# The last layer's output product: high and low token halves side by side as one stationary operand, results staged in the accumulator's dead tiles

### What is the reference?

```python
def _L3_cond_ref(x, y, weight, mask, bias):
    masked_w = weight * mask[None, :, :]             # (8, 256, 256)
    w_bot = jnp.einsum('bg,got->bot', y, masked_w)   # a 256x256 matrix for each sample
    return jnp.einsum('bnt,bot->bno', x, w_bot) + bias
...
x = x + _L3_cond_ref(x, cond_8, L3_cond_weight, L3_cond_mask, L3_cond_bias)
```

### What does the change do?

High and low tokens of a sample now lie side by side in `xg` (64 high, 64 low), so that a stationary operand has 128 columns, and each feature chunk takes two matmuls: this operand with the low and with the high part of the matrix. The output bank then has 128 rows: rows 0 to 63 hold the product of the high tokens, rows 64 to 127 that of the low tokens (the low x low term is now in it too). ScalarE copies the upper rows to `gel`, VectorE adds them to the lower rows, and GpSimd adds the bias afterwards, in place. The result is staged in `acc`, in the tile whose tokens were the source of the pair. In the last group (from pair 24 on) VectorE also splits the low tokens of tiles 13 to 15, and for odd pairs it adds the bias to the copied upper rows itself, before the sum. The splits of a tile are two instructions, one to a feature chunk. The loops of GpSimd and of the stores are written out.

```diff
@@ -1769,9 +1769,12 @@
     s_p = sem("s_p")
     s_bias3 = sem("s_bias3")
     s_o = sem("s_o")
-    s_out = [sem(f"s_out_{u}") for u in range(2)]
-    s_out_last = sem("s_out_last")
+    s_upper = sem("s_upper")
+    s_biased = sem("s_biased")
+    s_self = sem("s_self3")
+    s_out = sem("s_out")
     before_last = (NG - 1) * GB // 2
+    last_tiles = (NG - 1) * GB // BLK + 1
 
     def pair_of(g, p):
 
@@ -1783,24 +1786,34 @@
             ms = range(2 * p + 2, min(2 * p + 4, NBK))
         return 8 * g + p, 4 * g + p // 2, ms
 
-    def tokens(ap):
-        return ap.rearrange("p k (b t) -> p k b t", b=BLK)
+    xs = xg[:, :, :, :].rearrange("p u c t -> p u (c t)").rearrange(
+        "p u (k b h t) -> p u k b h t", k=KD, b=BLK, h=2)
 
     def tile_lo(eng, tile, u, done):
 
         eng.wait_ge(s_xhi, tile + 1)
-        eng.tensor_tensor(tokens(xg[:, u, KD:, :]), acc[:, ds(tile * BLK, BLK), :, :]
-                          .rearrange("p b k t -> p k b t"),
-                          tokens(xg[:, u, 0:KD, :].bitcast(F32)), ALU.subtract).then_inc(done, 1)
+        for k in range(KD):
+            m = eng.tensor_tensor(xs[:, u, k, :, 1, :], acc[:, ds(tile * BLK, BLK), k, :],
+                                  xs[:, u, k, :, 0, :].bitcast(F32), ALU.subtract)
+        m.then_inc(done, 1)
+
+    def by_self(pair):
+        return pair >= before_last and pair % 2 == 1
+
+    def bias_rows(rows):
+        return bias3_b[rows, :].unsqueeze(1).broadcast_to([TOK, 2, D])
+
+    def rows_of(pair):
+        return slice(pair % 2 * TOK, (pair % 2 + 1) * TOK)
 
     def staged(pair):
 
-        if isinstance(pair, int) and pair >= before_last:
-            at = (pair - before_last) * 2 * CH
-            ap = mem["parts"][0:TOK, at:at + 2 * CH].bitcast(F32)
-        else:
-            ap = gel[0:TOK, pair % 2, :]
+        t = pair // 2
+        ap = acc[rows_of(pair), t * BLK:(t + 1) * BLK, :, :].rearrange("p b k t -> p (b k t)")
         return ap.rearrange("p (b o) -> p b o", b=2)
+
+    def upper(pair):
+        return gel[TOK:, pair % 2, :].rearrange("p (b o) -> p b o", b=2)
 
     with nc.Block() as block:
         @block.tensor
@@ -1820,18 +1833,21 @@
                         wait(pe, s_blo, NBK * g)
                     if p % 2 == 0:
 
-                        pe.wait_ge(s_xlo if tile else s_xlo0, max(tile, 1))
+                        if 0 < tile < last_tiles:
+                            pe.wait_ge(s_xlo, tile)
+                        else:
+                            pe.wait_ge(s_xlo0, max(tile - last_tiles + 2, 1))
                     wait(pe, s_o, pair - 3)
                     for b in range(2):
-                        at = ((q % 2) * 2 + b) * TOK
+                        at = (q % 2) * 2 + b
                         w = [wbot(mem, g)[:, 2 * p + b, h, :] for h in range(2)]
                         if ms:
                             pe.wait_ge(s_blo, g * NBK + ms[b] - 3)
                         for k in range(KD):
-                            m = split3(mm, ps_o[q][0:TOK, b * D:(b + 1) * D],
-                                       xg[:, u, k, at:at + TOK], xg[:, u, KD + k, at:at + TOK],
-                                       w[0][:, k * D:(k + 1) * D], w[1][:, k * D:(k + 1) * D],
-                                       start=k == 0, stop=k == KD - 1)
+                            x = xs[:, u, k, at, :, :].rearrange("p h t -> p (h t)")
+                            for h in (1, 0):
+                                m = mm(ps_o[q][:, b * D:(b + 1) * D], x, w[h][:, k * D:(k + 1) * D],
+                                       start=k == 0 and h == 1, stop=k == KD - 1 and h == 0)
                             if b == 1 and k == KD - 1:
                                 m.then_inc(s_p, 1)
                             if ms:
@@ -1844,8 +1860,16 @@
         def _(se):
             def tile_hi(tile, u):
                 wait(se, s_p, 2 * tile - 2)
-                se.activation(tokens(xg[:, u, 0:KD, :]), acc[:, ds(tile * BLK, BLK), :, :]
-                              .rearrange("p b k t -> p k b t"), ACT.Copy).then_inc(s_xhi, 1)
+                for k in range(KD):
+                    m = se.activation(xs[:, u, k, :, 0, :], acc[:, ds(tile * BLK, BLK), k, :], ACT.Copy)
+                m.then_inc(s_xhi, 1)
+
+            def upper_out(pair):
+
+                se.wait_ge(s_p, pair + 1)
+                wait(se, s_o, pair - 1)
+                se.activation(upper(pair), ps_o[pair % 4][TOK:, :].rearrange("p (b o) -> p b o", b=2),
+                              ACT.Copy).then_inc(s_upper, 1)
 
             def hi(g, m, e):
                 se.wait_ge(s_b, (g - 1) * NBK + m + 1)
@@ -1855,21 +1879,38 @@
 
             for g in range(NG):
                 for p in range(GB // 2):
-                    _, tile, ms = pair_of(g, p)
+                    pair, tile, ms = pair_of(g, p)
                     if p == 0:
                         wait(se, s_p, 8 * g)
                     for m in ms:
                         hi(g + 1, m, m % 4)
                     if p % 2 == 0 and tile + 1 < NB // BLK:
                         tile_hi(tile + 1, (tile + 1) % 2)
+                    if pair > 0:
+                        upper_out(pair - 1)
+            upper_out(NB // 2 - 1)
 
         @block.gpsimd
         def _(pool):
 
-            tile_lo(pool, 1, 1, s_xlo)
-            with pool.Fori(1, NB // BLK // 2) as i:
-                for u in range(2):
-                    tile_lo(pool, 2 * i + u, u, s_xlo)
+            def add_bias(pair, tiles, done):
+
+                pool.wait_ge(s_o, pair + 1)
+                wait(pool, s_xlo, tiles)
+                wait(pool, s_biased, done)
+                pool.tensor_tensor(staged(pair), staged(pair),
+                                   bias_rows(rows_of(pair)), ALU.add).then_inc(s_biased, 1)
+
+            pool.wait_ge(s_bias3, 16)
+            done = 0
+            for pair in range(NB // 2 + 1):
+                tile = pair // 2 + 1
+                if pair % 2 == 0 and tile < last_tiles:
+                    wait(pool, s_biased, done)
+                    tile_lo(pool, tile, tile % 2, s_xlo)
+                if pair > 1 and not by_self(pair - 2):
+                    add_bias(pair - 2, min(tile, last_tiles - 1), done)
+                    done += 1
 
         @block.vector
         def _(dve):
@@ -1878,38 +1919,45 @@
                 nc.vector.tensor_tensor(mixed(mem, g, m, 1), built(ps_b[e]), mixed(mem, g, m, 0).bitcast(F32),
                                         ALU.subtract).then_inc(s_blo, 1)
 
+            def sum_out(pair):
+
+                dve.wait_ge(s_upper, pair + 1)
+                if by_self(pair):
+                    if pair == before_last + 1:
+                        dve.wait_ge(s_bias3, 16)
+                    nc.vector.tensor_tensor(upper(pair), upper(pair), bias_rows(slice(TOK, P)), ALU.add)\
+                        .then_inc(s_self, 1)
+                    dve.wait_ge(s_self, (pair - before_last) // 2 + 1)
+                nc.vector.tensor_tensor(staged(pair), ps_o[pair % 4][0:TOK, :].rearrange("p (b o) -> p b o", b=2),
+                                        upper(pair), ALU.add).then_inc(s_o, 1)
+
             tile_lo(nc.vector, 0, 0, s_xlo0)
             for g in range(NG):
                 for p in range(GB // 2):
                     pair, _, ms = pair_of(g, p)
                     for m in ms:
                         lo(g + 1, m, m % 4)
-                    if pair == 0:
-                        dve.wait_ge(s_bias3, 16)
-                    dve.wait_ge(s_p, pair + 1)
-                    if g < NG - 1:
-                        wait(dve, s_out[p % 2], 16 * (pair // 2))
-                    nc.vector.tensor_tensor(
-                        staged(pair),
-                        ps_o[p % 4][0:TOK, :].rearrange("p (b o) -> p b o", b=2),
-                        bias3_b[0:TOK, :].unsqueeze(1).broadcast_to([TOK, 2, D]), ALU.add).then_inc(s_o, 1)
+                    tile = pair // 2 + 1
+                    if pair % 2 == 0 and last_tiles <= tile < NB // BLK:
+                        tile_lo(nc.vector, tile, tile % 2, s_xlo0)
+                    if pair > 0:
+                        sum_out(pair - 1)
+            sum_out(NB // 2 - 1)
 
         @block.sync
         def _(sp):
             sp.dma_start(bias3_b[:, :], bias3).then_inc(s_bias3, 16)
 
-            def store(pair, src, done):
-                sp.wait_ge(s_o, pair + 1)
-                sp.dma_start(out_tok[ds(pair * 2, 2), :, :].rearrange("b t o -> t b o"), src).then_inc(done, 16)
-
-            with sp.Fori(0, before_last // 2) as i:
-                for u in range(2):
-                    store(2 * i + u, staged(u), s_out[u])
-            for pair in range(before_last, NB // 2):
-                store(pair, staged(pair), s_out_last)
-            for u in range(2):
-                sp.wait_ge(s_out[u], 16 * (before_last // 2))
-            sp.wait_ge(s_out_last, 16 * (NB // 2 - before_last))
```

(10 more changed lines are left out.)

### Where does the old version spend its time?

How to read it: one execution, slowest core, us unless ns; L and a number is a source line. 1 busy time by engine, 2 the same in 40 slices (tenths; PEclk the granted TensorE clock), 3 DMA queues, 4 the chain that set the end, 5 groups by cost and what they waited for, 6 DMA issues and landing times. The chain is left out here.

```text
span 1231.7 us, 27265 instructions
## 1 busy us (share of the span) xinstructions
PE 1197.1 (97%) x8180; PEld 1054.4 (86%) x8180; DVE 890.6 (72%) x1352; ACT 709.1 (58%) x1185; POOL 451.9 (37%) x716
## 2 busy tenths in 40 slices
PE   7889999999999999999999999999998999999898
PEld 7778888888888888888888888899998999999787
DVE  7956676767777766776677677777776888887575
ACT  4345555555555555555555555666666777766353
POOL 5541132223213233332343333233223566767222
PEclk9899999999999999999999999999998999999999
DMA  5132444444444444444444444566682555453122
GB/s 147 66 129 103 163 169 149 142 156 162 160 163 169 160 141 157 155 158 162 168 168 140 157 149 155 167 215 218 211 241 79 185 189 168 175 179 103 28 54 66
DMA packets 57139, 185.48 MB, mean 151 GB/s; under 512 B 6368, under 2 KB 29152, under 8 KB 57056
## 3 DMA queue, kind: packets, MB, share of 16 engines
q1 hardware_dynamic: 57056, 184.45, 44.7%
HBM read 177.09 MB, written 7.34 MB: 150 GB/s over the span
## 5 line engine op out<-in xcount | busy, mean ns | idle before, releaser
L735 PE MATMUL bank<-xg,whl 128*128 128x256 f32 (+1 forms) x736 | 222.6, 303 | 3.8 <-POOL xg L1445 3.6
L737 PE MATMUL bank<-xg,whl 128*128 128x256 f32 (+1 forms) x736 | 221.1, 300 | 0.0
L736 PE MATMUL bank<-xg,whl 128*128 128x256 f32 (+1 forms) x736 | 221.0, 300 | 0.0
L735 PE MATMUL bank<-ahl,whl 128*128 128x256 f32 (+1 forms) x608 | 207.8, 342 | 8.5 <-DVE ahl L518 5.7
L957 POOL TENSOR_TENSOR acc<-acc,y 128x128 f32 x168 | 105.3, 627 | 274.6 <-DVE y L1265 201.8
L737 PE MATMUL bank<-ahl,whl 128*128 128x256 f32 (+1 forms) x608 | 202.4, 333 | 0.0
L736 PE MATMUL bank<-ahl,whl 128*128 128x256 f32 (+1 forms) x608 | 201.9, 332 | 0.0
L1137 ACT ACTIVATE ahl<-bank 128x512 fp32r<-128x512 f32 x136 | 81.6, 600 | 156.7 <-DVE bank L1218 156.7
L1218 DVE TENSOR_TENSOR bank<-bank,gel 128x512 f32<-128x512 f32 x136 | 94.9, 698 | 77.2 <-ACT gel L1131 38.8
L735 PEld LDWEIGHTS bank<-xg,whl 128*128 128x128 f32 x736 | 138.6, 188 | 12.2 <-issue 5.9
L736 PEld LDWEIGHTS bank<-xg,whl 128*128 128x128 f32 x736 | 138.7, 189 | 5.9
(11 more groups left out here) (192 smaller groups left out, 2782.6 us busy)
## 6 DMA issues: line engine op xcount, KB each, us to landing
raw<-in_w SPq DMA_DIRECT2D x208, 768.0 KB, 4.4
acc<-in_x SPq DMA_DIRECT2D x8, 512.0 KB, 3.7
parts<-w_parts SPq DMA_DIRECT2D x16, 256.0 KB, 5.5
out<-gel SPq DMA_DIRECT2D x24, 128.0 KB, 2.4
stage<-in_weight SPq DMA_DIRECT2D x16, 128.0 KB, 3.8
stage<-in_mask SPq DMA_DIRECT2D x16, 128.0 KB, 4.0
w_parts<-stage SPq DMA_DIRECT2D x32, 64.0 KB, 3.6
w_parts<-last SPq DMA_DIRECT2D x16, 64.0 KB, 3.9
```

The lines of the kernel that those rows point to most:

```text
L735: mm(out, w_lo, x_hi, start=start, stop=False, **kw)
L736: mm(out, w_hi, x_lo, start=False, stop=False, **kw)
L737: return mm(out, w_hi, x_hi, start=False, stop=stop, **kw)
```

### How fast was the old version?

| | before |
|---|---|
| time, median of 3 runs | 1231.69 us (1230.74 to 1233.67) |
| the profiled execution: its time, its span | 1233.43 us, 1231.7 us |
| TensorE busy, share of the span | 1197.1 us, 97% |
| VectorE, ScalarE, GpSimd busy | 890.6 us (72%), 709.1 us (58%), 451.9 us (37%) |
| TensorE / VectorE / ScalarE / GpSimd busy of 24 us, from 1162 to 1186 us | 23.86 / 17.41 / 12.24 / 5.14 us |
| the same of 22 us, from 1186 to 1208 us | 21.84 / 15.81 / 11.63 / 5.14 us |
| the same of 24 us, from 1208 to 1232 us | 18.79 / 11.42 / 5.92 / 6.38 us |
| granted TensorE clock in these three stretches | 1.00 |

### What was expected?

TensorE was taken to bound the last layer until its last group. 2.3 us won in each of three groups, 7 us together, with the last group's gain and longer end cancelling: 1231.7 - 7 = 1224.7; predicted 1224.5 us, range 1219 to 1230.

### Faster or slower?

New time over old: 1.0023, so close to no change.

The changed kernel takes 1234.84 us (median of 9 runs, 1233.41 to 1237.58), the kernel before 1232.29 us (9 runs, 1230.74 to 1233.67). The ratio is 1.0023, with a 95% interval of 1.0014 to 1.0032: slower, by 2.55 us between the medians and some 2.8 us by the ratio, where 7 us less were forecast.

What follows compares the result with a forecast made beforehand.

Steps and rivals of the forecast that it cites:

- TensorE sets the pace up to the last group: Last layer: TensorE is busy 23.86 of 24 us at full granted clock; only the last group ends in VectorE and stores.
- A third of the output matmuls saves 0.117 us each less a little, 3.5 us in each group: Last layer: output matmuls fall from 384 to 256, TensorE's work from 44.8 to 30.6 us, 3.5 us less per group.
- The token chain doesn't shrink and costs about 1.2 us more in a group: Between tiles: ScalarE's then GpSimd's split costs TensorE some 0.4 us more per tile, leaving 2.3 us won per group.
- In the last group VectorE replaces TensorE as the limit with 10 us of work, so that nothing is won or lost: Last group: TensorE's work falls from 11.2 to 7.6 us, VectorE's rises to 10 us; perhaps 1 us won, cancelled by the end.
- GpSimd as nearly full: GpSimd with two bias additions a tile, some 1.3 us each: 3.9 us of work in 4.2 us, full but fitting.
- The end grows by 1 us: End of the kernel: ScalarE's copy and the bias addition before the last sum add about 1 us.
- The strongest way to end slower: Token chain falls behind GpSimd's additions and VectorE's sums; tiles cost over 5.1 us as before, plus longer tail: 1234 us.

### Why the kernel got slower where it was forecast faster

**The main cause is that in the last group VectorE and GpSimd block each other.** The change gives GpSimd the bias additions, 1.28 us each, and VectorE the token splits of tiles 13 to 15 and four bias additions, both with two operands in SBUF. While a GpSimd addition runs, such an instruction doesn't get on: the three splits took 7.30 us, the last bias addition 1.70 us. With GpSimd's additions from pair 20 on cut to a few columns, and VectorE's program unchanged, they took 2.33 and 0.69 us, the last group fell from 18.30 to 12.38 us, and the kernel from 1234.84 to 1229.23 us, below the 1232.1 us of the kernel before in those runs. It also goes the other way: a GpSimd addition that started 0.05 us after such a VectorE instruction took 1.78 us. This is the rule of the Trainium skill, SBUF — State Buffer, section "Who interferes with whom": a VectorE instruction with two SBUF inputs contends with a GpSimd instruction that reads SBUF, for a shared pair of ports held as an exclusive lock, and one with at most one SBUF input, outside certain modes, doesn't. The trace agrees in both halves: the last bias addition of VectorE ended 0.55 us after GpSimd's, while the sums, with one operand in PSUM, stayed at 0.68 to 0.69 us.

Point by point ("chunk" is what TensorE does for one sample and one feature chunk: its output matmuls, three before and two after, and the eight build matmuls behind them where there are builds):

- *TensorE sets the pace up to the last group.* Right for the kernel before: it was busy 64.4 of 66.2 us there. In the changed kernel only in part, since the token chain sets the pace of two tiles in each group (third point).
- *A third of the output matmuls saves 0.117 us each less a little, 3.5 us in each group.* This term was too large. The distance of matmuls that follow each other (0.117 us with 64 stationary columns, 0.119 us with 128) holds only in a run of such matmuls. In three quarters of the first three groups' chunks two matmuls stand between eight builds, and there a chunk fell from 0.628 to 0.567 us, 0.061 us, not 0.112. With 24 such chunks and 8 others to a group the saving is 24 x 0.061 + 8 x 0.112 = 2.4 us, 7.1 us in three. With 64 stationary columns in the same two matmuls a chunk took 0.515 us. So 0.05 us of each chunk is the wider load. The Trainium skill, TensorE: Matmul & The Clock Gate, section "LDWEIGHTS (loading the stationary operand)", gives the load P / 1.2 ns for P columns; 64 columns more are then 53 ns by estimate, which is about the difference measured, 52 ns.
- *The token chain doesn't shrink and costs about 1.2 us more in a group.* Right in mechanism, and near in size. The chain runs from a tile's first matmul over its first four chunks and their builds, ScalarE's copy of the last block built and ScalarE's part of the split to GpSimd's part, behind which the next tile starts. Its last links in the changed kernel's second group:

```profile
1176.42 0.71 ACT L1864 ACTIVATE xg<-acc 128x256 fp32r<-128x256 f32 x2
1177.28 1.42 POOL L1796 TENSOR_TENSOR xg<-acc,xg 128x256 fp32r<-128x256 f32 x2 [1.05 <-ACT xg L1864]
1178.75 0.50 PE L1849 MATMUL bank<-wodd,xg 128*128 128x256 f32 x2 [0.60 <-POOL xg L1796]
```

  The four chunks took 0.24 us less than before, but the two parts of the split, each of two instructions now, took 0.71 and 1.42 us in place of 0.62 and 1.29. So the tiles in the middle of this group start 5.32 and 5.32 us apart, in place of 5.38 and 5.53. Chunks held up at the start of a tile cost 1.0, 1.4 and 1.4 us in the three groups, 0.3 us each before: 0.7, 1.1 and 1.1 us more. In two cases, 0.35 us each at the second tile of the second and third group, GpSimd's split came late because of two bias additions ahead of it (in the third group ScalarE's part was ready at 1192.07 us and the split began at 1192.74). The forecast left out that the same chain also leads to the last group's first tile: TensorE stands idle 1.86 us there in place of 1.30 and starts 0.10 us after GpSimd's split ends, and the third group's last tile got 0.04 us shorter where the other groups' got 0.6. The sum is 7.1 - 2.9 - 0.6 = 3.6 us; 3.5 were measured, where 7 were forecast.
- *In the last group VectorE replaces TensorE as the limit with 10 us of work, so that nothing is won or lost.* VectorE did become the limit, but its work was sized from instructions that ran alone: it was busy 17.63 us. With GpSimd's additions short it was busy 11.63 us (the forecast had left out sums of the third group's last pairs) and the group took 12.38 us beside 12.10 before, about as forecast. The missing 6 us are the step that turned the sign. The rows to doubt it by were there: the same forecast counted GpSimd as nearly full with additions that read and write SBUF.
- *The end grows by 1 us.* The copy and the addition before the last sum are there (0.6 and 0.7 us when undisturbed), and the last bias addition took 1.0 us more because GpSimd's last one ran.
- *The strongest way to end slower.* It gave 1234 us, near the 1234.84 measured, but by luck: it put the loss on tiles of the first groups that come as late as before, behind GpSimd's additions. The tiles in the middle of a group did come almost as late, but GpSimd stood idle for 1.0 us before their splits and waited for ScalarE; its additions held up only one tile in each of two groups, by 0.35 us. Those three groups still won 3.5 us. The loss was in the last alone.

Moving the splits to VectorE isn't the fault by itself. With them back on GpSimd the kernel took 1235.25 us: there the splits stand in GpSimd's program behind additions of 1.3 us, and TensorE waits 2.16 and 2.90 us for two of them. What neither placement avoids is GpSimd's additions, 10.9 us of them in the last group. Whether a kernel that keeps these additions off GpSimd there would be faster was not tried.

### What carries over to other kernels?

Before work is moved to GpSimd, list what VectorE runs at that time with two operands in SBUF: its durations alone don't hold then, and the pair can cost nearly the sum of both (here 0.69 and 1.28 us became 1.81 us from first start to last end). A price per matmul read from a long run of equal ones doesn't hold between short matmuls, where a wider stationary load shows. Where a chain over several engines leads from one tile to the next, faster matmuls gain only what they take off that chain. The last stage of a pipeline has to be summed by itself, since a backlog that a steady stage hides (here additions for four earlier pairs) is worked off there.

### What else the runs showed of the hardware

The waits also went with a lower clock of TensorE. The granted clock in the last group was 0.75 of full speed, and its last tile ran at the lower level, 1.2 GHz: these are stretches of the changed kernel.

```profile
1210.67:1222.11 11.44, 7.22 (x48) 6.32 (x48) 11.16 (x13) 5.20 (x11) 7.87 (x6) 0.91 0.30 69
1222.11:1225.90 3.79, 3.79 (x16) 3.49 (x16) 3.63 (x6) 1.18 (x2) 1.61 (x1) 0.50 0.30 69
```

In the 11.4 us before, TensorE was busy 7.2, with waits of up to 2.17 us. The last 16 matmuls took 3.79 us, where 16 at full clock took 2.16. Little of it reached the end: VectorE was busy with earlier pairs until 1226.37 us and then waited 0.19 us. With GpSimd's additions cut TensorE waited at most 0.29 us in this group, and the clock stayed at 0.99. With the splits back on GpSimd it waited 2.16 and 2.90 us, and its last 32 matmuls ran at a granted clock of 0.69.
